# Two attention layers on one core: the products with the values of two steps made in one PSUM bank

**Profile.** How to read it: one execution, slowest core, us unless ns; L and a number is a source line. 1 busy time by engine, 2 the same in 40 slices (tenths; PEclk the granted TensorE clock), 3 DMA queues, 4 the chain that set the end, 5 groups by cost and what they waited for, 6 DMA issues and landing times.

```text
span 1526.3 us, 42645 instructions
## 1 busy us (share of the span) xinstructions
PE 1457.2 (95%) x15148; PEld 1136.9 (74%) x15148; DVE 1080.2 (71%) x3412; ACT 1134.5 (74%) x2696; POOL 889.9 (58%) x1192
## 2 busy tenths in 40 slices
PE   6988999999999999999999999999999999999897
PEld 4656777787777777777777877777777777876675
DVE  5535777677677777777777777777767777767697
ACT  3544787877778787787777778787787877877587
POOL 3557765847477474755747476583756747463520
PEclk9998999999999999999999999999999999999999
DMA  4004323342222433233243212434222243313250
GB/s 139 15 15 165 122 116 129 122 153 112 108 75 111 153 125 126 80 129 112 111 153 126 112 59 115 147 126 149 94 116 88 112 153 125 118 57 145 81 226 15
DMA packets 88959, 173.17 MB, mean 113 GB/s; under 512 B 12464, under 2 KB 55984, under 8 KB 88752
## 3 DMA queue, kind: packets, MB, share of 16 engines
q1 hardware_dynamic: 88752, 170.46, 30.1%
HBM read 27.81 MB, written 8.39 MB: 24 GB/s over the span
## 4 chain that ended last, share of the span: by engine, by line
PE 68%; issue 9%; POOL 9%; DVE 8%; ACT 5%; SPq 1%; DMA 1%; DVEq 0%; POOLq 0%; ACTq 0%
PE work L465 15%; PE turn L445 14%; PE score L478 8%; PE work L516 7%; PE score L488 6%; PE work L522 6%; PE score L483 5%; PE work L600 4%; POOL inv_norm L933 3%; PE work L445 3%; DVE prob L643 2%; POOL parts L905 2%; ACT prob_t L786 2%; ACT prob L777 1%; DVE prob L655 1%
## 5 line engine op out<-in xcount | busy, mean ns | idle before, releaser
L643 DVE CUSTOM_DVE_ANT_0 prob<-score,mask_sb 128x512 f32<-128x512 f32 x768 | 523.3, 684 | 289.0 <-PE score L478 210.5
L777 ACT ACTIVATE prob<-prob,row_min 128x512 f32<-128x512 f32 x768 | 560.4, 730 | 102.9 <-DVE row_min L643 97.8
L786 ACT COPY prob_t<-turn 128x512 f32<-128x512 f32 x768 | 446.4, 583 | 235.2 <-PE turn L445 232.7
L445 PE MATMUL turn<-ident,prob 128*128 128x128 f32 x3072 | 463.4, 273 | 13.6 <-ACT prob_t L786 7.0
L445 PEld LDWEIGHTS turn<-ident,prob 128*128 128x128 f32 x3072 | 378.2, 141 | 109.8 <-issue 24.5
L655 DVE SCALAR_TENSOR_TENSOR prob<-score,prob 128x512 f32<-128x512 f32 x512 | 350.5, 686 | 13.6 <-PE score L488 10.7
L956 POOL TENSOR_SCALAR prob<-prob,sum 128x512 f32<-128x512 f32 x256 | 176.9, 693 | 262.4 <-DVE sum L651 254.1
L483 PE MATMUL score<-stacks 128*128 128x512 f32 x512 | 232.9, 455 | 0.7
L488 PE MATMUL score<-stacks 128*128 128x512 f32 x512 | 225.0, 443 | 2.0 <-DVE row_min L643 1.0
L488 PEld LDWEIGHTS score<-stacks 128*128 128x128 f32 x512 | 95.8, 189 | 101.6 <-issue 85.9
L777 ACT ACTIVATION_READ_ACCUMULATOR prob<-prob,row_min 128x1 f32 x768 | 149.3, 194 | 0.0
(11 more groups left out here) (103 smaller groups left out, 2054.0 us busy)
## 6 DMA issues: line engine op xcount, KB each, us to landing
stacks<-parts SPq DMA_DIRECT2D x384, 256.0 KB, 2.5
stacks<-parts SPq DMA_DIRECT2D x256, 128.0 KB, 2.4
tok<-x_dram SPq DMA_DIRECT2D x16, 512.0 KB, 4.0
adj_raw<-adj_dram SPq DMA_DIRECT2D x32, 256.0 KB, 4.7
x_kept<-x_dram SPq DMA_DIRECT2D x16, 512.0 KB, 4.1
out_dram<-x_kept SPq DMA_DIRECT2D x16, 512.0 KB, 3.0
tok_v<-wq_dram SPq DMA_DIRECT2D x1, 256.0 KB, 4.5
tok_v<-wk_dram SPq DMA_DIRECT2D x1, 256.0 KB, 4.9
```

Source lines behind the costliest of these rows:

```text
L445: return nc.tensor.transpose(dst, src, ident[:, :])
L643: nc.vector.tensor_tensor_reduce(out=prob[:, r, :], in0=score_bank[plan.score_ring[u.n] % SCORE_BANKS][:, :], in1=(mask0, mask1)[layer][:, ...
L777: nc.scalar.activation(prob[:, r, :], prob[:, r, :], ACT.Exp, bias=row_min[:, r:r + 1], scale=-1.0, accum_out=total).then_inc(exped, 1)
L786: nc.scalar.copy(prob_t[:, u.n % TURN_RING].rearrange("p c q -> p (c q)"), turn_bank[u.n % 2][:, :]).then_inc(turn_copied, 1)
```

**Starting point.**

| | before |
|---|---|
| time, median of 3 | 1525.94 us |
| the profiled execution | 1528.09 us, its span 1526.3 us |
| granted TensorE clock | 0.992 |
| busy: PE, PEld | 1457.2 us (95%), 1136.9 us (74%) |
| busy: DVE, ACT, POOL | 1080.2 us (71%), 1134.5 us (74%), 889.9 us (58%) |
| chain that ended last | PE 68%, issue 9%, POOL 9%, DVE 8%, ACT 5% |

**Computes.**

```python
h = relu(layernorm(x))                       # layer 0, per graph [512, 256]
q, k, v = h @ Wq, h @ Wk, h @ Wv             # 4 heads of 64
attn = softmax(where(adj, q @ k.T / 8, -max))
x = x + (attn @ v) @ Wo + bo

h = relu(layernorm(x))                       # layer 1, 8 heads of 32
m = h @ map_w.T + map_b
n = m / max(norm(m, per head), 1e-8)
q, k = m @ q_w.T + q_b, m @ k_w.T + k_b
p = softmax(where(adj, -1e10, q @ k.T / sqrt(32)))
a = ((n @ n.T) > 0.1) * keep * p             # 512 x 512 per head
sem = h @ gcn_map_w.T + gcn_map_b
x = x + relu((a @ sem) @ gcn_W.T / (a.sum(-1) + 1))
```

**Change tried.** The products of two steps, an even one and the odd one behind it, are made together in one fill, seven slots behind the last unit of the odd step: in slots 6, 18, 30 and 42 of the body. The bank holds X of both steps in its first half and Y of both in its second, and one ScalarE copy of up to 512 columns empties it. The ring of turned weights has 13 places for 9, and the copy into a place waits for the product of the pair that last read it.

```diff
-TURN_RING = 9
+TURN_RING = 13
...
-LAG_COS, LAG_SELECT, LAG_TURN, LAG_PV = 2, 2, 5, 7
+LAG_COS, LAG_SELECT, LAG_TURN = 2, 2, 5
+
+LAG_PV, PV_STEPS = 7, 2
...
-            for step in range(STEPS):
+            for step in range(PV_STEPS - 1, STEPS, PV_STEPS):
                 if (k, step) in ended:
                     self.fills[ended[k, step] + LAG_PV].append(("pv", k, step))
...
+    def pv_of(self, u):
+
+        return "pv", u.graph - 1 if u.kind == "X" else u.graph + 1, u.step // PV_STEPS * PV_STEPS + PV_STEPS - 1
...
+                x_col = step % PV_STEPS * P
+                y_col = PV_STEPS * P + x_col
...
-                            last = nc.tensor.matmul(dst[D0 * u.j + i:D0 * u.j + i + D1, 0:P],
+                            last = nc.tensor.matmul(dst[D0 * u.j + i:D0 * u.j + i + D1, x_col:x_col + P],
...
-                        last = nc.tensor.matmul(dst[D1 * u.j:D1 * u.j + D1, P:2 * P],
+                        last = nc.tensor.matmul(dst[D1 * u.j:D1 * u.j + D1, y_col:y_col + P],
...
-                    last = times_values(dst, g, part)
+                    for n in range(PV_STEPS):
+                        last = times_values(dst, g, part + 1 - PV_STEPS + n)
...
-                    old = plan.units[u.n - TURN_RING]
-                    body = old.graph - 1 if old.kind == "X" else old.graph + 1
-                    act.wait_ge(bank_filled, plan.bank_no["pv", body, old.step] + 1)
+                    act.wait_ge(bank_filled, plan.bank_no[plan.pv_of(plan.units[u.n - TURN_RING])] + 1)
...
-                               t * P:(t + 1) * P]
-                    cols = src[:, 0 if has_x else P:2 * P if has_y else P]
-                    nc.scalar.copy(rows, cols.rearrange("p (w q) -> p w q", q=P)).then_inc(emptied, 1)
+                               (t + 1 - PV_STEPS) * P:(t + 1) * P]
+                    cols = src[:, :].rearrange("p (w q) -> p w q", q=PV_STEPS * P)[:, 0 if has_x else 1:2 if has_y else 1]
+                    nc.scalar.copy(rows, cols).then_inc(emptied, 1)
```

**Predicted.** The prediction took TensorE, busy 95% of the span, as the bound: 1526 us less 5 for saved form changes, plus 27 for the slot 26 wait, less some 4 for an earlier chain, gave 1544 us, between 1520 and 1560.

**Effect.** Change in run time: +5.1%.

The kernel after takes 1604.5 us, the median of 4 runs (1599.57 to 1607.46), against 1526.36 us before: a ratio of 1.051, 95% interval 1.0481 to 1.0538. It is 78 us slower, where 18 us were forecast. The profiled execution took 1605.54 us, its span is 1603.8 us, and the granted clock fell from 0.992 to 0.978.

What follows compares the result with a forecast made beforehand.

Steps and rivals of the forecast that it cites:

- The change of tile form: Between a turn and the next X scores: one change fewer per pair saves some 0.1 us, 5 us in all, perhaps 10.
- The wait in slot 26: TensorE's turn of the scaled rows waits for GpSimd; without slot 24's product it grows by 15 x 1.8 = 27 us.
- An earlier start of GpSimd's chain: GpSimd's chain towards the scaled rows starts a little earlier, taking some 4 us off the sum.
- the strongest way to the other side: Less loaded ScalarE and VectorE start GpSimd's chain about 2 us earlier; slot 26's wait stays 1.1 us: 1517 us; faster: 0.18.
- no term for the clock: The sum held only the saved form changes, slot 26's wait and the earlier chain; a clock fall got no size.
- the product of slot 36 counted as a small loss: TensorE may reach q0 in slot 37 earlier than GpSimd's parts: a possible smaller loss, given no size.
- The remaining losses: Smaller losses may come where TensorE reaches the layer 1 maps, slot 14, earlier than GpSimd's parts; no size given.
- The copy into the ring with no slack: ScalarE's copy into the ring now waits for the pair's product in the same slot: a possible smaller loss, no size.

**Why the prediction was right in direction and far off in size.**

The main cause of the 78 us is that the products with the values, moved to every other step, no longer stand between TensorE and the results of GpSimd that it asks for next. Two holes, stretches in which TensorE stands still, opened or grew in each body of 48 slots: the one in slot 26 from 0.94 to 2.83 us, and one of 1.35 us in slot 37 where there was none. Behind the larger one TensorE's clock fell to half in nine of 13 bodies, behind the smaller one in one. With the turn of the scaled rows set two slots later, and all else as in the kernel after, it took 1550.8 us for 1604.5: this one hole and its clock were 53.7 of the 78 us. In the kernel before, with nothing paired, moving one product from slot 24 to 30 cost 36.5 us, and moving the one of slot 36 to 42 cost 21.3 us.

- **The change of tile form was sized right.** TensorE goes over to 128x32 tiles for the products with the values and back, and the pair leaves one such passage out. The prediction had 0.1 us saved in a pair, 5 us in all, perhaps 10. Turn to next X scores, two steps took 4.82 us before and 4.69 after: 0.13 us in a pair, 9 us in about 70 pairs. It was lost among the waits.
- **The wait in slot 26 was foreseen and its size was right.** The prediction had 15 x 1.8 = 27 us; the wait of TensorE for the scaled rows went from 16.6 to 44.3 us, by 27.7. An earlier start of GpSimd's chain, the work that ends in the scaled rows, was to take off some 4 us, and by the strongest way to the other side 2 us in each body. It did not come: from the q1 product to the turn it is 10.26 us before and 10.25 after.
- **The step that failed first: no term for the clock.** The prediction's sum took a wait of 3 us as costing 3 us. In the kernel after four turns behind the hole took 1.05 us for 0.60, the granted clock there was 0.50, and over the span it was 0.978 for 0.992. With 2.1 us of unused products in the hole the kernel took 1583.9 us, 20.6 less, with the clock at 0.991. A body at full clock is 95.07 us long for 90.90, which makes 54.2 of the 72.2 us that 13 bodies lost and leaves 18.0 us for the clock; the two ways of taking it give 18 to 21 us. The Trainium skill, "TensorE: Matmul & The Clock Gate", Part 1, has the gate fall to half rate on an idle engine, and calls the number of slow products at a kernel's start run-variable. The trace agrees with the first, and here the fall varied within one run: of two equal waits of 2.83 us, one was followed by 0.50 and one by 1.00. With the products of a pair made one slot earlier, 14 waits of 2.79 to 2.83 us were followed by no fall in the repeated bodies. What decides this is not shown.
- **The second step that failed, as large as the first: the product of slot 36 counted as a small loss.** Each product of the projections takes the activations in a high and a low part, which GpSimd makes. The prediction named q0, the layer 0 query product in slot 37, as a place where TensorE may come too early, and gave it nothing in the sum. The low part of the activations was ready 0.17 us ahead of q0 before, so most of the 1.9 us taken out became a hole, 1.65 us from start to start: TensorE's waits for low parts went from 1.0 to 21.7 us, 17.5 us of them at q0, and moving this product alone cost 21.3 us. The view by line of waits shows no such margin: it says what waited, not what nearly did. GpSimd's timeline had it.
- **The remaining losses are small one by one and were read from the traces alone.** The prediction named the first of the places and gave it nothing in the sum. From start to start, in a body of each kernel at full clock, the layer 1 map in slot 14, which waits for GpSimd's low part, comes 0.43 us later behind its turn, the out projection of slot 7, which waits for ScalarE's copy of the joint bank, with the score product behind it 0.34 us, and the products at a turn early in the body that waits for GpSimd's scaled weights 0.28 us. That is 1.05 us a body, some 14 us in 13 bodies. No run took these apart.
- **The copy into the ring with no slack cost nothing that a run shows.** ScalarE's 174 us of idle time is the eye-catching line of the page after. With the pair made one slot earlier that wait was gone and the kernel took 1601.7 us, though ScalarE then waited 121.0 us for the same product at another copy. With the turn of the scaled rows moved the wait stayed, at 180.3 us, and 53.7 us came back. TensorE itself waited for the copies into the ring 7.0 us before and 8.9 us after.

What stays open: setting q0 one slot later as well gave 1549.7 us for 1550.8, since the wait went over to another result of GpSimd. Whether a better order of GpSimd's work in slots 33 to 40 would give the 24 us that are left was not tried.

**What to carry to other kernels.**

Work on the engine that bounds a kernel can also be the cover of another engine's latency. Before moving a piece of it, list for each later operand the time from its being ready to its use: here it was below zero in slot 26 and 0.17 us in slot 37, and a piece of 1.9 us was taken from in front of both. Where it went it covered nothing: slot 30 grew by 1.74 us. Batching pays the saved switch (0.13 us) and loses the whole piece (1.9 us) where such a margin is short. The product that uses a result of fixed latency should be moved with the work that covered it: two slots later gave back 53.7 us here.

**What the runs showed of the hardware.**

- A wait of 2.83 us on TensorE, in every body alike, was followed by a granted clock of 0.50 for over 5 us in some bodies and by 1.00 in others, and once a wait of 1.36 us was followed by 0.50; with waits of 0.9 us left beside the filling, the clock was 0.991 over the span.
- Adding 120 products that nobody uses, 15 times 2.10 us on TensorE, made a kernel 20.6 us faster.
- A wait behind turns costs more than the view of waits counts: 1.65 us of start-to-start time for 1.35 us of idle time. The four turns stand in the timeline with 0.66 us, and without a wait the next product starts 0.36 us behind their start; the view counts idle time only from the end of the 0.66 us.
